# A first stage ordered by need: loads, written rows, shares of chunks, squares on GpSimd, constant transposes ahead

**Trace summary.** The page is one execution under the profiler, slowest core; times in us unless marked ns, Lnnn a source line. Parts: engine busy times, 40 slices in busy tenths (PEclk is TensorE's granted clock), DMA queues, the critical chain, the costliest instruction groups (busy, mean ns, idle before and its releaser), DMA issues.

```text
span 2242.1 us, 34514 instructions; the slowest of 8 cores (2232.5 to 2242.1 us)
## 1 busy us (share of the span) xinstructions
PE 2172.3 (97%) x10910; PEld 1102.6 (49%) x11120; DVE 1539.6 (69%) x1694; ACT 902.3 (40%) x1512; POOL 747.4 (33%) x516
## 2 busy tenths in 40 slices
PE   4899999999999999999999999999999999999999
PEld 3565655646464655444444444444444444444444
DVE  6848687877869696826998898898898713232322
ACT  5456666666656566413434434434434400000000
POOL 4543535344443510002544544545545400000000
PEclk9999999999999999999999999999999999999999
DMA  9751524334251516462222222233333384535351
GB/s 281 226 144 55 154 77 131 105 89 133 62 150 44 156 63 168 109 174 90 76 94 94 76 94 88 92 101 119 109 97 121 103 267 121 170 105 163 110 158 53
DMA packets 109278, 270.31 MB, mean 121 GB/s; under 512 B 27312, under 2 KB 35632, under 8 KB 94256
## 3 DMA queue, kind: packets, MB, share of 16 engines
q1 hardware_dynamic: 90672, 234.54, 33.9%
q10 hardware_dynamic: 18432, 33.56, 5.4%
HBM read 223.49 MB, written 39.85 MB: 117 GB/s over the span
## 4 chain that ended last, share of the span: by engine, by line
PE 84%; DVE 8%; issue 3%; DMA 2%; SPq 1%; ACT 1%; POOL 0%; DVEq 0%; POOLq 0%; ACTq 0%
PE bank L802 33%; PE bank L830 17%; PE bank L654 10%; PE bank L659 10%; PE bank L692 4%; PE bank L784 4%; PE bank L727 4%; DVE rb L1028 1%; DMA wr<-dwp 1%; DVE bst L915 1%; PE bank L738 1%; PE bank L624 1%; DVE tsum L1008 1%; SPq L536 1%; DVE sqr L956 1%
## 5 line engine op out<-in xcount | busy, mean ns | idle before, releaser
L802 PE MATMUL bank<-bc,wc 128*128 128x512 bf16 x3513 | 770.0, 379 | 3.7
L802 PEld LDWEIGHTS bank<-bc,wc 128*128 128x128 bf16 x3584 | 350.7, 98 | 422.9
L1295 ACT ACTIVATE ebig<-bank,biasc 128x512 bf16<-128x512 f32 x512 | 348.4, 688 | 250.9 <-PE bank L692 233.4
L659 PE MATMUL bank<-xn,wbf 128*128 128x512 bf16 x1502 | 372.1, 379 | 1.3
L654 PE MATMUL bank<-wbf,xn 128*128 128x256 bf16 x2048 | 261.0, 273 | 3.3 <-ACT v L1266 1.6
L1484 POOL CAST wbf<-wf 128x512 bf16<-128x512 f32 x192 | 207.6, 1106 | 131.2 <-DMA wf<-wip 90.4
L659 PEld LDWEIGHTS bank<-xn,wbf 128*128 128x128 bf16 x1536 | 150.3, 98 | 181.9 <-issue 4.3
L654 PEld LDWEIGHTS bank<-wbf,xn 128*128 128x128 bf16 x2048 | 200.9, 98 | 66.9 <-issue 5.2
L830 PE MATMUL bank<-wc,hres 128*128 128x512 bf16 x1003 | 220.7, 379 | 1.5 <-DVE wc L1080 0.4
L1080 DVE TENSOR_SCALAR wc<-wr 128x4096 bf16<-128x4096 bf16 x32 | 39.5, 1233 | 263.6 <-PE bank L830 233.0
L830 PE MATMUL bank<-wc,hback 128*128 128x512 bf16 x879 | 199.0, 381 | 4.6 <-DVE wc L1080 3.6
(11 more groups left out here) (103 smaller groups left out, 2448.8 us busy)
## 6 DMA issues: line engine op xcount, KB each, us to landing
wf<-wip SPq DMA_DIRECT2D x192, 256.0 KB, 3.6
wr<-gbp SPq DMA_DIRECT2D x32, 1024.0 KB, 4.8
wr<-ubp SPq DMA_DIRECT2D x32, 1024.0 KB, 6.1
wr<-dwp SPq DMA_DIRECT2D x32, 1024.0 KB, 5.0
xt<-xb SPq DMA_DIRECT2D x16, 1024.0 KB, 11.0
wf<-wop SPq DMA_DIRECT2D x64, 256.0 KB, 4.3
wobs<-wst SPq DMA_DIRECT2D x64, 128.0 KB, 3.4
wob<-wobs SPq DMA_DIRECT2D x4, 2048.0 KB, 10.6
```

What stands on the lines that cost most here:

```text
L659: m = e.matmul(self.pj[n % 2][:, :], self.wbf[0 if kind[0] == "Q" else 1][:, c * 256 + half:c * 256 + half + 128], self.xn2[t][:, c * 512: ...
L802: m = e.matmul(self.bank[n % 8][:, :], self.wc[j % 2][:, w * 1024 + c * 128:w * 1024 + (c + 1) * 128], self.bc[b][:, c, :], start=(c == 0) ...
L1295: e.activation(self.ebig[:, kb * 512:kb * 512 + 512], self.psc[n % 2][:, :], AF.Exp, bias=self.biasc[g % 2][:, hh:hh + 1], scale=SCALE).th ...
```

**Starting point.**

| | us |
|---|---|
| device time, median of 3 | 2245.32 (2243.51 to 2521.6) |
| device time of the profiled execution | 2243.83 |
| its span, slowest core (core 2) | 2242.1 |
| spans of the eight cores | 2232.5 to 2242.1 |
| TensorE matmul busy | 2172.3 (97%) |
| VectorE busy | 1539.6 (69%) |
| ScalarE busy | 902.3 (40%) |
| GpSimd busy | 747.4 (33%) |

**Reference program.**

```python
xn = layernorm(x)                                  # x: (4, 2048, 2048) float32
# attention, on a second layernorm of xn
Xn = layernorm(xn) * ln_w + ln_b
Q, K, V = split(Xn @ W_in, 3)                      # 16 heads of 128
Q, K = rope(Q), rope(K)                            # first 64 channels of a head are rotated
probs = softmax(Q @ K.T / sqrt(128))
attn = (probs @ V) @ W_out + xn
# feed-forward, dequantised weights
ffn = (silu(xn @ Wg.T) * (xn @ Wu.T)) @ Wd.T
x = x + attn + ffn
```

**Modification.**

- 40 transposes of the identity by itself run after the second tile's statistics, before the first rows.
- Shares of chunks: VectorE evicts 4, 8, 5 and 5 of the 16 chunks of the four blocks, where it took 8 of each; ScalarE the others. Counts of the semaphores follow (`OUT`).
- For every block the transposes of three rows of the first four chunks are issued before the wait for its last row (`LAST`); before, this was so for blocks 0 and 1.
- The sums of squares (`join_squares`) of the first pair of heads are added by GpSimd in place of VectorE.
- The Q tile 0 and the K tile 0 are projected by halves of the contraction, and norms are placed within later projections.
- Row tile 15 is loaded, and its statistics taken, before 13 and 14; loads, weight parts, written rows (`YBUF` gives their buffers) and stores are put in another order on SyncE and GpSimd, and the order of statistics, turns and evictions on VectorE and ScalarE follows.

```diff
@@ -98,7 +98,19 @@
 ROWS = [2, 3, 4, 0, 1, 5, 6, 7]
 NORMALISED = [(1, 0), (2, 0), (3, 0), (4, 1), (0, 2), (0, 3), (5, 0), (0, 0)]
 
-BY_SCALAR, BY_POOL = (4, 5, 7, 8), (1, 3, 5, 8)
+YBUF = [0, 1, 2, 3, 0, 1, 0, 1]
+
+COMING = list(range(13)) + [15, 13, 14]
+ORD = [COMING.index(_t) for _t in range(16)]
+
+
+BY_SCALAR, BY_POOL = [(3, 4), (5, 5), (7, 7), (7, 8)], [(0, 1), (3, 3), (4, 5), (8, 8)]
+LAST = [3, 3, 3, 2]
+
+BY_VECTOR = [(1, 3, 5, 7), tuple(range(1, 16, 2)), (1, 4, 7, 10, 13), (1, 4, 7, 10, 13)]
+BY_REST = [tuple(_c for _c in range(16) if _c not in _cs) for _cs in BY_VECTOR]
+OUT = [(_n % 16 in BY_VECTOR[_n // 16], sum((_i % 16 in BY_VECTOR[_i // 16]) == (_n % 16 in BY_VECTOR[_n // 16])
+                                            for _i in range(_n + 1))) for _n in range(64)]
 
 
 class Program:
...
@@ -338,36 +350,37 @@
         self.load_turns(e, 0)
         for q in range(8, 12):
             self.load_wpart(e, q)
+        self.store_y(e, 0)
 
         e.wait_ge(self.s_tr, 16)
-        for t in (9, 10):
-            e.wait_ge(self.s_y, t - 8)
-            self.load_x(e, t)
+        self.load_x(e, 9)
         for q in range(12, 16):
             self.load_wpart(e, q)
+        self.store_y(e, 1)
+        self.load_x(e, 10)
         self.load_turns(e, 1)
-        for n in (0, 1):
-            self.store_y(e, n)
+        for q in range(16, 20):
+            self.load_wpart(e, q)
+        self.store_y(e, 2)
+        for q in range(20, 24):
+            self.load_wpart(e, q)
         e.wait_ge(self.s_tr, 32)
-        e.wait_ge(self.s_y, 3)
         self.load_x(e, 11)
-        for q in range(16, 24):
-            self.load_wpart(e, q)
-        for n in (2, 3):
-            self.store_y(e, n)
+        self.store_y(e, 3)
         e.wait_ge(self.s_y, 6)
         self.load_x(e, 12)
-        for n in (4, 5):
-            self.store_y(e, n)
-        for t in (13, 14):
-            e.wait_ge(self.s_y, t - 6)
-            self.load_x(e, t)
+        self.store_y(e, 4)
+        for q in (2, 3):
+            e.wait_ge(self.s_yd[q], 16)
+        self.load_x(e, 15)
+        self.store_y(e, 5)
+        e.wait_ge(self.s_y, 7)
+        self.load_x(e, 13)
+        e.wait_ge(self.s_y, 8)
+        self.load_x(e, 14)
+        self.load_turns(e, 2)
         for n in (6, 7):
             self.store_y(e, n)
-        for q in (2, 3):
-            e.wait_ge(self.s_yd[q], 32)
-        self.load_x(e, 15)
-        self.load_turns(e, 2)
         self.load_turns(e, 3)
         self.load_w(e, 3)
         self.load_w(e, 4)
...
@@ -489,7 +502,8 @@
     def store_y(self, e, n):
         t = ROWS[n]
         e.wait_ge(self.s_y, n + 1)
-        e.dma_start(out=self.d["xns"][t * 128:(t + 1) * 128, :], in_=self.y[n % 4][:, :]).then_inc(self.s_yd[n % 4], 16)
+        e.dma_start(out=self.d["xns"][t * 128:(t + 1) * 128, :], in_=self.y[YBUF[n]][:, :]
+                    ).then_inc(self.s_yd[YBUF[n]], 16)
 
     def spill_ctx(self, e, h):
         e.wait_ge(self.s_cx, 2 * h + 2)
...
@@ -550,32 +564,32 @@
 
         e.wait_ge(self.s_const[2], 16)
 
+        e.wait_ge(self.s_bs, 2)
+        for _ in range(40):
+            e.transpose(self.pmi[:, 0:128], self.idf[:, :], self.idf[:, :])
+
         self.ahead_tensor(e, 0)
         self.chunks_tensor(e, 0, range(ND))
 
-        for half in (0, 8):
-            for x in "RP":
-                for c in range(half, half + 8):
-                    self.proj_tensor(e, 0, PLACE[0]["Q" + x, 0], c)
+        self.halves_tensor(e, "Q", 0)
 
         self.ahead_tensor(e, 1)
         self.chunks_tensor(e, 1, range(ND))
         self.pair_tensor(e, "Q", 1)
-        self.norm_tensor(e, 0, 0)
-        self.pair_tensor(e, "K", 0)
-        self.norm_tensor(e, 0, 1)
-        self.pair_tensor(e, "K", 1)
-        self.values_tensor(e, 0)
+        self.halves_tensor(e, "K", 0, 0)
+        self.pair_tensor(e, "K", 1, 1)
+        for t in range(4):
+            self.values_tensor(e, t)
         self.norm_tensor(e, 0, 2)
-        for t in (1, 2, 3):
-            self.values_tensor(e, t)
-        self.norm_tensor(e, 0, 3)
-
+
+        self.ahead_tensor(e, 2)
         for c in range(ND):
             self.chunks_tensor(e, 2, (c,))
             self.values_tensor(e, 4 + c // 4, c % 4)
+        self.norm_tensor(e, 0, 3)
         self.pair_tensor(e, "K", 2)
 
+        self.ahead_tensor(e, 3)
         for c in range(ND):
             self.chunks_tensor(e, 3, (c,))
             self.values_tensor(e, 8 + c // 4, c % 4)
...
@@ -588,37 +602,43 @@
 
     def ahead_tensor(self, e, k):
 
-        e.wait_ge(self.s_xha, 3 + 2 * k)
-        if k:
-            e.wait_ge(self.s_xhp, 3)
+        self.rows_tensor(e, k, 0)
         for c in range(4):
             self.taken_chunk(e, 16 * k + c)
-            for i in range(3):
-                self.transpose_tensor(e, k, c, i)
+            for i in range(4):
+                if i != LAST[k]:
+                    self.transpose_tensor(e, k, c, i)
+
+    def rows_tensor(self, e, k, all_four):
+
+        e.wait_ge(self.s_xha, BY_SCALAR[k][all_four])
+        if k == 1 and all_four:
+            e.wait_ge(self.s_xhv, 1)
+        if BY_POOL[k][all_four] and (k or not all_four):
+            e.wait_ge(self.s_xhp, BY_POOL[k][all_four])
 
     def chunks_tensor(self, e, k, cs):
 
         if cs[0] == 0:
-            e.wait_ge(self.s_xha, BY_SCALAR[k])
-            if k == 1:
-                e.wait_ge(self.s_xhv, 1)
-            elif k:
-                e.wait_ge(self.s_xhp, BY_POOL[k])
+            self.rows_tensor(e, k, 1)
         for c in cs:
             if k == 0 and c == 8:
 
-                e.wait_ge(self.s_xhp, BY_POOL[0])
-            begun = k < 2 and c < 4
-            if not begun:
+                e.wait_ge(self.s_xhp, BY_POOL[0][1])
+            if c >= 4:
                 self.taken_chunk(e, 16 * k + c)
-            for i in range(3 if begun else 0, 4):
+            for i in range(4) if c >= 4 else (LAST[k],):
                 m = self.transpose_tensor(e, k, c, i)
             m.then_inc(self.s_tr, 1)
 
     def taken_chunk(self, e, n):
 
         if n >= 4:
-            e.wait_ge(self.s_td if n % 2 else self.s_te, (n - 4) // 2 + 1)
+            self.out_tensor_chunk(e, n - 4)
+
+    def out_tensor_chunk(self, e, n):
+        by_vector, count = OUT[n]
+        e.wait_ge(self.s_td if by_vector else self.s_te, count)
 
     def transpose_tensor(self, e, k, c, i):
         return e.transpose(self.pst[c % 4][:, i * 128:(i + 1) * 128], self.xt[4 * k + i][:, c * 128:(c + 1) * 128],
...
@@ -626,13 +646,24 @@
 
     def ready_tensor(self, e, k):
 
-        e.wait_ge(self.s_te, 8 * (k + 1))
-        e.wait_ge(self.s_td, 8 * (k + 1))
-
-    def pair_tensor(self, e, kind, t):
+        self.out_tensor_chunk(e, 16 * k + 15 - (15 in BY_VECTOR[k]))
+        self.out_tensor_chunk(e, 16 * k + max(BY_VECTOR[k]))
+
+    def pair_tensor(self, e, kind, t, norm=None):
         for x in "RP":
             for c in range(ND):
                 self.proj_tensor(e, 0, PLACE[0][kind + x, t], c)
+            if x == "R" and norm is not None:
+                self.norm_tensor(e, 0, norm)
+
+    def halves_tensor(self, e, kind, t, norm=None):
+
+        for half in (0, 8):
+            for x in "RP":
+                for c in range(half, half + 8):
+                    self.proj_tensor(e, 0, PLACE[0][kind + x, t], c)
+                if half and x == "R" and norm is not None:
+                    self.norm_tensor(e, 0, norm)
 
     def values_tensor(self, e, t, quarter=None):
         for c in range(ND) if quarter is None else range(4 * quarter, 4 * quarter + 4):
...
@@ -862,11 +893,13 @@
         self.down_vector(e)
 
     def first_vector(self, e):
-        for t in range(6):
+        for t in range(5):
             self.stats_vector(e, t)
         e.wait_ge(self.s_const[0], 16)
         e.wait_ge(self.s_const[1], 16)
-        self.odd_vector(e, 0, range(1, ND, 2))
+        self.odd_vector(e, 0, (1, 3))
+        self.stats_vector(e, 5)
+        self.odd_vector(e, 0, (5, 7))
         self.stats_vector(e, 6)
         self.stats_vector(e, 7)
 
@@ -874,49 +907,47 @@
         e.wait_ge(self.s_sc, 8)
         e.tensor_scalar(self.xt[7][:, :], self.xt[7][:, :], self.ngm[:, 7:8], self.sc[:, 7:8], ALU.add, ALU.mult
                         ).then_inc(self.s_xhv, 1)
-        self.odd_vector(e, 1, range(1, ND, 2))
+        self.odd_vector(e, 1, BY_VECTOR[1])
+        self.turn_vector(e, 0, 0)
         self.stats_vector(e, 8)
-        self.turn_vector(e, 0, 0)
-        self.join_vector(e, 0, 0)
         self.stats_vector(e, 9)
         self.norm_vector(e, 0, 0)
+        self.stats_vector(e, 10)
         self.turn_vector(e, 0, 1)
-        self.join_vector(e, 0, 1)
-        self.stats_vector(e, 10)
+        self.turn_vector(e, 0, 2)
         self.norm_vector(e, 0, 1)
-        self.turn_vector(e, 0, 2)
-        self.join_vector(e, 0, 2)
         self.stats_vector(e, 11)
-        self.turn_vector(e, 0, 3)
-        self.join_vector(e, 0, 3)
```

(109 more changed lines are left out.)

**After the run.** New time over old: 0.9983, so close to no change.

Over 20 executions each the median went from 2246.15 to 2242.22 us; the ratio is 0.9983, 95% interval 0.9976 to 0.9991: faster, by far less than 2%, and by 3.9 us where 14 were forecast. Ratios leave out executions in which cores ran at a lower clock than others, but for two of 2260 us in the run with row 7 first, which widen its interval.

The account below looks back on a forecast made before the run. TensorE was taken to bound the kernel, with gaps mainly in the first stage: 18.8 us idle plus 5 us slow clock, 23.8 us, some 14 regained, so 2245.3 - 14 = 2231 us, range 2221 to 2243 us.

Parts of the forecast that it names:

- Of 23.8 us of idle time and slow clock some 14 come back: First stage, TensorE: 18.8 us idle after the start plus 5 us of half-rate transposes, of which some 14 us are regained.
- named waits: TensorE's first-stage idle time: 6.1 us for the joined squares and 2.6 us for a VectorE eviction behind row tile 5's statistics.
- VectorE holds rows and squares back, and taking work from it is the gain: First stage: TensorE follows VectorE, so taking the joins and ten evictions from VectorE moves the end by nearly everything gained.
- The sums' own term: First stage: TensorE's wait for the joined squares, 6.1 us of the 18.8 us idle after the start.
- The remainder stays as waits for loads in one queue: First stage: what is not regained of 23.8 us stays as waits for loads sharing one queue with weights and written rows.
- The slow stretches cost 5 us: First stage: transposes after each longer gap run at half rate, about 5 us in all, estimated from the spacing of groups.
- The constant transposes are about neutral: Before the first rows: 40 transposes from about 20.5 to near 26 us, about neutral, since what follows runs at full clock.
- The wait for the first rows stays, and what the stage gains moves the end: Kernel start: the 24.4 us wait stays; nearly all gained in the first stage shortens the whole, later stages waiting on TensorE alone.

**Why the prediction had the right sign and over three times the gain.**

The main cause of the small gain: the waits taken out of the first stage came back as others, because GpSimd does its work in one fixed order and in the new order the V weights and one load stand behind work that itself waits. TensorE's idle time from the first rows to the first scores only fell from 17.6 to 15.7 us on the mean of the cores. Four V tiles took 15.2 us after the change; with the weight casts moved ahead on GpSimd alone they took 7.7. The V matmuls and transposes of block 3 took 17.8 us; with row 7 written before row tile 12 (their order before the change), so that row tile 14 could be loaded 5 us sooner on the mean, they took 15.0. With both, the kernel took 2234.3 us. That run, like all the others, brings the written rows back for the feed-forward by plain transfers and leaves their transposition out; the changed kernel with such transfers took 2238.9 us, and the kernel before, beside them, 2243.3. So 9 of the 14 us forecast came with both orders mended, and the two orders are shown to hold 4.6 of the 10 us that were missing.

- **Of 23.8 us of idle time and slow clock some 14 come back.** This is the step that failed. 3.5 us came back at the first scores on the mean of the cores (1.9 us of idle time and 2.0 of TensorE's busy time, less 0.3 as the first rows came later), and 3.9 in the whole time. The sum took named waits as if each could be removed by itself; each stood in front of another.
- **VectorE holds rows and squares back, and taking work from it is the gain.** It held them back before, 6.1 us for the sums on the slowest core, and it was relieved of 14.9 us of work in the first 260 us. But with the six sums put back on VectorE the kernel took 2238.8 us, the same as with them on GpSimd (2238.9): on that run's slowest core TensorE waits 3.65 us for the second sum, and finds the V weights cast when it gets to them. The wait for VectorE's evictions, 2.6 us on the slowest core before, was 3.4 us after the change. The sums' own term was worth nothing here, since the four V tiles ended at about the same time either way: block 2 even starts 0.8 us sooner with the sums back on VectorE.
- **The remainder stays as waits for loads in one queue.** Half right. The casts of V's first four weight parts waited 7 us for their load before the change and for none after it; they stood behind a row that waited 3.2 us for its scale, a turn and a sum. That this order is the cause is shown by the run with the casts ahead: the last V cast ended at 76.5 us on the mean, where it had ended at 82.5 after the change and 79.6 before it. Loads stand next in line: with that order the casts waited 3.7 us for data on one core, and the last row of block 2 was 3.9 us late on another.
- **The slow stretches cost 5 us.** The stretches after a gap are real and are still there: in the 50 V matmuls from 84.0 us on, which follow the waits for weights, the granted clock is near half, 1.2 GHz, for most of the time, as these rows of the changed kernel's slowest core show (columns: stretch, then busy time of TensorE, its weight loads, VectorE, ScalarE and GpSimd, the granted clock, the share of the DMA engines and GB/s):

```profile
80.00:85.00 5.00, 2.15 (x9) 1.00 (x10) 0.43 (x1) 0.30 (x1) 2.54 (x5) 0.50 0.96 360
85.00:90.00 5.00, 5.00 (x28) 3.52 (x26) 2.89 (x6) 0.47 (x2) 1.10 (x1) 0.54 1.02 319
```

  Since the gaps moved and did not go, the half clock moved with them: between the first rows and the first scores the granted clock was 0.95 on the mean of the cores before and after the change, and 0.98 with both orders mended. The size was about right: 0.95 over the 126.5 us of the slowest core before is 6.3 us lost, an estimate. TensorE's busy time in that stretch fell by 2.0 us (109.1 to 107.2).
- **The constant transposes are about neutral.** The outcome is right: without them the kernel took 2238.7 us, with them 2238.9. The reason given is not: they ran from 15.1 to 21.0 us and not from 20.5 to 26, since the row at 18.03 us in the list of the kernel before, from which the start was read, is the third tile's statistics (the second tile's ended at 17.5 us before the change, and at 14.9 after it). So they ended before the first rows at 22.3 us. Had they run when forecast, they would have stood in front of those rows; that they did not was luck.
- **The wait for the first rows stays, and what the stage gains moves the end.** Right for this change: the first rows come at 22.4 us before and 22.7 after, on the mean, and from the first scores to the end it takes 2088.9 and 2088.5 us. It would not have held for the whole forecast: with both orders mended the first scores come 6.3 us sooner than in the changed kernel with plain transfers, and 2.1 of these us are lost again behind them, where TensorE waits longer for weights of the down stage (3.2 us for 1.4).

What is left with both orders mended is 12.1 us of idle time. How much of that the loads alone would give back stays open: no run with fewer bytes loaded or stored was measured. The figures by stage come from one execution of each kernel on eight cores.

**What to carry to other kernels.**

Before a wait is counted as a gain, look for what ends next behind it: list for each engine when the following inputs are ready, not only the one that ends the wait now. On an engine that works in order, put what the bottleneck needs next ahead of anything that may itself wait; a stalled row in front of a cast costs again where a ring of few buffers lets the next loads start only when the casts are done: here the last two V casts then waited 2.5 us for their loads on the slowest core. Work moved to an idle engine is free only if it doesn't stand in front of such work. And a gain in one stage can be lost in part in a later one whose inputs do not come sooner by as much.

**What the runs showed of the hardware.**

GpSimd and VectorE were slower when both were at work: four casts took 2.28 us on GpSimd at 40.6 us, and 3.67 us at 71.8 us, while VectorE ran turns (changed kernel, core 7); the two 64-row adds of a turn took 3.37 us on VectorE at 57.3 us, while GpSimd wrote rows and cast, and 1.39 us at 141.4 us, while GpSimd stood idle. The Trainium skill, page "SBUF — State Buffer", section "Who interferes with whom", states that a VectorE instruction with two SBUF inputs contends with a GpSimd instruction that reads SBUF, and that the order of issue decides which of the two blocks. These durations agree with it; no run here isolates it.

The spread between cores is as large as the effect: the first scores of the changed kernel come between 140.9 and 149.1 us on the eight cores of one execution, and the core with the latest ones was the slowest of that execution. A gain of 3.5 us on the mean was 2.1 on the latest core.
